# Two fused stages in an AdaLN block: gather, second norm and attention's prologue; grouped route, experts and output

## The edit

In the first stage the gather, the residual, the norm, the projections and the rope are in attention's own block. Batch 0 goes first through gather, norm and projection alone; the other batches of the norm are placed between the pieces of the prologue, on all engines. The gathered rows lie in the softmax buffers. The 1 MB of attention's weights is loaded in the same block.

In the second stage, route, experts and output are one block. Gate and up run 33 chunks ahead of down, with their products in a ring of 36. The first 28 chunks are multiplied on GpSimd while VectorE routes. The routing weights are no longer spread by a matmul from three bf16 parts: they are transposed in fp32, stored in DRAM, and loaded back broadcast over 64 partitions each, 2.1 MB a batch in four transfers, into two buffers; batch b's load waits until the products of batch b - 2 are done. VectorE multiplies in place in the ring, and each batch's output is transposed and stored when it is done.

```diff
-EARLY = 2
+EARLY = 28
...
+        PTS = sb("PT", [P, 20, T])
+        PT = [[PTS[:, 5 * i + u, :] for u in range(5)] for i in range(4)]
+        gtok = PTS[:, 10:18, :].rearrange("p b (k d) -> p (b k) d", d=P)
+        sq = [PTS[:, 18 + i, :] for i in range(2)]
...
+        def pe_tokens(pe, b):
+            pe.wait_ge(weighted_ready, 4 * b + 4)
+            if b >= 1:
+                pe.wait_ge(x_ready, b)
+            for k in range(4):
+                last = nc.tensor.transpose(psS[0][:, k * P:(k + 1) * P], gtok[:, 4 * b + k, :], ident)
+            last.then_inc(gps_ready, 1)
+        def pe_center(pe, b):
+            pe.wait_ge(x_ready, b + 1)
+            if b >= 1:
+                pe.wait_ge(copied, b)
+            nc.tensor.matmul(psS[1][:, :], center, tile(xT, b), start=True, stop=True).then_inc(xc_ready, 1)
+        def pe_variance(pe, b):
+            pe.wait_ge(sq_ready, b + 1)
+            if b >= 1:
+                pe.wait_ge(sd_ready, b)
+            for k in range(4):
+                last = nc.tensor.matmul(psO[:, k:k + 1], sq[b % 2][:, k * P:(k + 1) * P], mean, start=True, stop=True)
+            last.then_inc(var_ready, 1)
+        def pe_rows(pe, b):
+            pe.wait_ge(rs_ready, b + 1)
+            if b >= 1:
+                pe.wait_ge(scaled, b)
+            for k in range(4):
+                at = 4 * b + k
+                last = nc.tensor.matmul(psS[2][:, k * P:(k + 1) * P], rs[:, at:at + 1].to_broadcast([P, P]), ident, start=True, stop=True)
+            last.then_inc(rb_ready, 1)
+        def act_weights(act, b):
+            act.wait_ge(gathered[b], 64)
+            for at in range(4 * b, 4 * b + 4):
+                nc.scalar.activation(gtok[:, at, :], gtok[:, at, :], ACT.Copy, scale=cw[:, at:at + 1]).then_inc(weighted_ready, 1)
+        def act_square(act, b):
+            act.wait_ge(copied, b + 1)
+            if b >= 2:
+                act.wait_ge(var_ready, b - 1)
+            nc.scalar.activation(sq[b % 2][:, :], tile(hT, b), ACT.Square).then_inc(sq_ready, 1)
+        def act_deviation(act, b):
+            act.wait_ge(var_ready, b + 1)
+            nc.scalar.activation(four(sd, b), psO[:, 0:4], ACT.Sqrt, bias=eps).then_inc(sd_ready, 1)
+        def act_shift(act, b):
+            act.wait_ge(scaled, b + 1)
+            nc.scalar.activation(tile(hT, b), tile(hT, b), ACT.Identity, bias=shift(b)).then_inc(h_ready, 1)
+        def dve_residual(dve, b):
+            dve.wait_ge(gps_ready, b + 1)
+            nc.vector.scalar_tensor_tensor(tile(xT, b), psS[0][:, :], moe_gate(b), tile(xT, b), ALU.mult, ALU.add).then_inc(x_ready, 1)
+        def dve_centered(dve, b):
+            dve.wait_ge(xc_ready, b + 1)
+            nc.vector.tensor_copy(tile(hT, b), psS[1][:, :]).then_inc(copied, 1)
+        def dve_reciprocal(dve, b):
+            dve.wait_ge(sd_ready, b + 1)
+            nc.vector.reciprocal(four(rs, b), four(sd, b)).then_inc(rs_ready, 1)
+        def dve_scale(dve, b):
+            dve.wait_ge(rb_ready, b + 1)
+            dve.wait_ge(sq_ready, b + 1)
+            nc.vector.scalar_tensor_tensor(tile(hT, b), tile(hT, b), scale(b), psS[2][:, :], ALU.mult, ALU.mult).then_inc(scaled, 1)
+        def pool_gather(pool, first, last):
+            for at in range(first, last):
+                nc.gpsimd.indirect_dma_start(gtok[:, at, :], None, results, bass.IndirectOffsetOnAxis(ap=gather_at[:, at:at + 1], axis=0)
+                                             ).then_inc(gathered[at // 4], 16)
+        def pe_lead(pe, n):
+            if n < B:
+                pe_tokens(pe, n)
+            if 1 <= n - 1 < B:
+                pe_center(pe, n - 1)
+            if 1 <= n - 2 < B:
+                pe_variance(pe, n - 2)
+            if 1 <= n - 3 < B:
+                pe_rows(pe, n - 3)
...
+                sp.dma_start(W3[:, :], pack3).then_inc(fetched, 16)
...
-                pe.wait_ge(act_init, 2)
-                for n, (b, name) in enumerate([(b, name) for b in range(2) for name in PRO]):
-                    pe_use(pe, name, n or None, b, 0)
-                pe.wait_ge(hb_ready, 1)
+                pe_tokens(pe, 0)
+                pe_center(pe, 0)
+                pe_variance(pe, 0)
+                pe_rows(pe, 0)
+                pe_tokens(pe, 1)
+                pe.wait_ge(fetched, 16)
+                pe.wait_ge(h_ready, 1)
+                for n, name in enumerate(PRO):
+                    pe_use(pe, name, n or None, 0, 0)
+                for n in range(2, 6):
+                    pe_lead(pe, n)
+                pe.wait_ge(h_ready, 2)
+                for n, name in enumerate(PRO):
+                    pe_use(pe, name, n + 4, 1, 0)
+                pe.wait_ge(act_copy, 3)
                 pe_use(pe, "V", 8, 0, 0)
+                for n in range(6, B):
+                    pe_lead(pe, n)
                 pe.sem_inc(PV_done, 1)
                 pe.wait_ge(st_loaded[0], LOADS)
                 pe_maxima(pe, 0, 0, 0, 0, NG)
                 pe.wait_ge(m_step, 5)
                 pe_use(pe, "MA", 9, 0, 0)
+                for n in range(B, B + 3):
+                    pe_lead(pe, n)
                 pe_maxima(pe, NG, 0, 1, 0, NG)
                 pe.wait_ge(m_step, 10)
                 pe_use(pe, "MB", 10, 0, 0)
                 pe.wait_ge(m_loaded[0], 16)
                 pe.wait_ge(ones_loaded, 32)
...
+                pool_gather(pool, 0, 16)
+                pool_rope(pool, 0, 0, 0, 2)
+                pool_gather(pool, 16, 18)
+                pool_rope(pool, 0, 0, 1, 2)
+                pool_gather(pool, 18, 20)
+                pool_rope(pool, 0, 0, 2, 2)
+                pool_rope(pool, 0, 1, 0, 4)
+                pool_gather(pool, 20, 22)
+                pool_rope(pool, 0, 1, 1, 4)
+                pool_gather(pool, 22, 24)
+                pool_rope(pool, 0, 1, 2, 4)
...
+                pool_gather(pool, 24, NT)
+                for x in range(2):
+                    for step in range(3):
+                        pool_rope(pool, 1, x, step, 2 * x + 6)
...
+    CHUNKS = B * FC
+    RING = 36
+    LAG = 33
+    COPIES = 27
...
+        HU = sb("HU", [P, RING, T])
+        CB = [sb(f"CB{i}", [P, RC, T]) for i in range(2)]
+        SG, UC = ([sb(f"{n}{i}", [P, T]) for i in range(2)] for n in ("SG", "UC"))
...
+                pe_queue(pe, "L", 0)
...
+                for i in range(END):
+                    if i == COPIES:
+                        for b in range(B):
+                            pe_queue(pe, "CP", b)
+                    if i < CHUNKS:
+                        b, c = divmod(i, FC)
+                        if i >= 2:
+                            pe.wait_ge(SG_ready, i - 1)
+                        nc.tensor.matmul(psG[i % 2][:, :], w("gate_w")[:, c * P:(c + 1) * P], batch(hT, b), start=True, stop=True).then_inc(G_ready, 1)
+                        if 2 <= i < EARLY + 2:
+                            pe.wait_ge(UC_ready, i - 1)
+                        elif i >= 2:
+                            pe.wait_ge(HU_ready, i - EARLY - 1)
+                        nc.tensor.matmul(psU[i % 2][:, :], w("up_w")[:, c * P:(c + 1) * P], batch(hT, b), start=True, stop=True).then_inc(U_ready, 1)
+                    n = i - LAG
+                    if 0 <= n < CHUNKS:
+                        b, c = divmod(n, FC)
+                        if c == 0 and b >= 2:
+                            pe.wait_ge(x_done, b - 1)
+                        if c < RC:
+                            pe.wait_ge(HC_ready, routed(n) + 1)
+                        else:
+                            wait_product(pe, n)
+                        nc.tensor.matmul(psY[b % 2][:, :], w("down_w")[:, c * P:(c + 1) * P], HU[:, n % RING, :],
+                                         start=c == 0, stop=c == FC - 1).then_inc(D_done, 1)
+                    if i in OUT_AT:
+                        pe_queue(pe, "OUT", OUT_AT[i])
...
+                act_queue(act, "L", 0)
+                for i in range(END):
+                    if i == COPIES:
+                        for b in range(B):
+                            act_queue(act, "CP", b)
+                    if i < CHUNKS:
+                        act.wait_ge(G_ready, i + 1)
+                        if i >= 2:
+                            wait_product(act, i - 2)
+                        nc.scalar.activation(SG[i % 2][:, :], psG[i % 2][:, :], ACT.Silu).then_inc(SG_ready, 1)
+                        if i < EARLY:
+                            act.wait_ge(U_ready, i + 1)
+                            nc.scalar.copy(UC[i % 2][:, :], psU[i % 2][:, :]).then_inc(UC_ready, 1)
+                    if i in OUT_AT:
+                        act_queue(act, "OUT", OUT_AT[i])
...
+                for i in range(EARLY):
+                    pool.wait_ge(SG_ready, i + 1)
+                    pool.wait_ge(UC_ready, i + 1)
+                    nc.gpsimd.tensor_tensor(HU[:, i, :], SG[i % 2][:, :], UC[i % 2][:, :], ALU.mult).then_inc(HE_ready, 1)
...
```

(156 more changed lines are left out.)

230 lines of the change are left out of this document (65 added, 165 removed).

## What the kernel has to compute

```python
# end of layer 0: each token fetches its expert's row, weighted
gathered = yf[jnp.minimum(slot, E * capacity - 1)]
out_flat = jnp.where(valid[:, None], gathered, 0.0) * combine_w[:, None]
# layer 1: q, k = _rope(...); causal softmax(q k^T / sqrt(8)) v; W_o
# layer 1 experts: 16 routed of width 64 in 4 groups (2 groups, then 4 experts, are kept), and a shared one of width 128
h = jax.nn.silu(g) * u
yo = jnp.einsum('tei,ehi->teh', h, down_w)
combine = jnp.zeros((T, E), tw.dtype).at[jnp.arange(T)[:, None], tidx].add(tw)
routed = jnp.einsum('te,teh->th', combine, yo)
```

## Where the time went without the edit

| what | value |
|---|---|
| time, median of 3 runs | 2022.4 us (2019.75 to 2032.22) |
| profiled execution, its own time | 2020.08 us |
| span of the profiled execution | 2018.4 us |
| TensorE busy | 1609.6 us (80%) |
| VectorE busy | 1350.4 us (67%) |
| ScalarE busy | 1008.6 us (50%) |
| GpSimd busy | 995.3 us (49%) |
| mean granted TensorE clock | 0.879 of full |
| moved by DMA | 145.41 MB |

### One profiled run, no edit

One profiled execution on the slowest core, in us unless ns is written; L12 is line 12 of the kernel. 1 busy time (PEld: TensorE's weight loads), 2 busy tenths in 40 slices (PEclk: granted clock), 3 DMA queues, 4 the chain that ended last, 5 costly groups with the idle time before them and its releaser, 6 DMA issues. The chain is left out here.

```text
span 2018.4 us, 23347 instructions
## 1 busy us (share of the span) xinstructions
PE 1609.6 (80%) x7291; PEld 726.9 (36%) x7291; DVE 1350.4 (67%) x1529; ACT 1008.6 (50%) x1641; POOL 995.3 (49%) x524
## 2 busy tenths in 40 slices
PE   7778878778878877865919646788898889879998
PEld 5222222222222222211717533354454444633333
DVE  3089999999999999997522113566666564384444
ACT  3577776777777777762304223144444455451121
POOL 1179999999999999997251253011111100050000
PEclk8988999998998898878859856599998889989999
DMA  3143444333344444431033212332222330100001
GB/s 143 29 112 96 102 105 103 95 100 96 99 105 105 105 105 105 101 100 37 5 89 91 74 37 68 93 80 61 55 67 63 81 81 3 47 1 0 0 0 42
DMA packets 78636, 145.41 MB, mean 72 GB/s; under 512 B 10214, under 2 KB 40782, under 8 KB 76854
## 3 DMA queue, kind: packets, MB, share of 16 engines
q1 hardware_dynamic: 75350, 134.98, 25.8%
q0 software_dynamic: 3216, 9.51, 1.4%
HBM read 87.27 MB, written 23.53 MB: 55 GB/s over the span
## 5 line engine op out<-in xcount | busy, mean ns | idle before, releaser
L614 POOL TENSOR_TENSOR PR<-H,CS 128x1024 f32<-128x1024 f32 x256 | 598.3, 2364 | 40.5 <-DVE H L590 20.6
L590 DVE TENSOR_TENSOR_SCAN H<-DA,X 128x1024 f32<-128x1024 f32 x192 | 431.0, 2272 | 0.0
L484 PE MATMUL psY<-PR,fold 128*64 128x512 f32 x1024 | 295.7, 672 | 6.3 <-POOL PR L614 6.3
L578 DVE TENSOR_TENSOR X<-DU,psB 128x1024 f32<-128x1024 f32 x192 | 235.7, 1228 | 58.6 <-DMA DU<-ab 36.4
L1322 ACT ACTIVATE a_PT<-a_psS 128x512 f32<-128x512 f32 x320 | 181.3, 601 | 156.8 <-PE a_psS L1226 153.1
L1369 DVE TENSOR_REDUCE a_MX<-a_psM 128x1 f32<-128x384 f32 (+3 forms) x352 | 206.4, 635 | 72.7 <-PE a_psM L1241 71.5
L566 ACT ACTIVATE DA<-DT,negA 128x511 f32<-128x511 f32 x384 | 249.5, 710 | 1.1
L1240 PE MATMUL a_psM<-a_kst,a_qst 72*128 72x512 bf16 (+3 forms) x512 | 148.8, 338 | 25.1 <-DMA a_kst<-scratch_k 14.4
L1225 PE MATMUL a_psS<-a_qst,a_kst 75*128 75x512 bf16 (+3 forms) x512 | 141.3, 324 | 16.5 <-DMA a_qst<-m_scratch 15.3
L625 POOL TENSOR_TENSOR XS<-DU,BS 128x1024 f32<-128x1024 f32 x64 | 150.9, 2358 | 0.0
L590 DVE TENSOR_TENSOR_SCAN H<-X,XS 128x1024 f32<-128x1024 f32 x64 | 146.1, 2283 | 3.7 <-POOL XS L625 3.4
(11 more groups left out here) (268 smaller groups left out, 2689.7 us busy)
## 6 DMA issues: line engine op xcount, KB each, us to landing
CS<-c_rows SPq DMA_DIRECT2D x128, 256.0 KB, 4.0
DT<-W SPq DMA_DIRECT2D x64, 256.0 KB, 4.3
DU<-ab SPq DMA_DIRECT2D x64, 256.0 KB, 4.0
BS<-c_rows SPq DMA_DIRECT2D x64, 256.0 KB, 4.3
scratch_q<-a_partsq SPq DMA_DIRECT2D x24, 384.0 KB, 3.3
a_qst<-scratch_q SPq DMA_DIRECT2D x8, 1152.0 KB
a_kst<-scratch_k SPq DMA_DIRECT2D x24, 384.0 KB
scratch_k<-a_partsk SPq DMA_DIRECT2D x8, 384.0 KB, 4.6
```

What stands on the lines that cost most here:

```text
L484: last = nc.tensor.matmul(psY[h * HP:(h + 1) * HP, n % 2 * T:(n % 2 + 1) * T], fold[:, :], chunk(PR[n % 4], h), start=False, stop=n >= NS - 2)
L578: nc.vector.tensor_tensor(both(X[s % 2][:, :]), DU[p][:, at:at + 2, :], psB[:, :].unsqueeze(1).to_broadcast([P, 2, T]), ALU.mult).then_inc ...
L590: nc.vector.tensor_tensor_scan(H[s % 4][:, :], decay, x, 0.0, ALU.mult, ALU.add).then_inc(scan_done, 1)
L614: nc.gpsimd.tensor_tensor(both(PR[s % 4][:, :]), both(H[s % 4][:, :]), CS[q % 2][:, s // 2 % 2, :].unsqueeze(1).to_broadcast([P, 2, T]), A ...
```

## Timing with the edit

The edit saved 3.2% of the run time.

| | before | after |
|---|---|---|
| time, median of 4 runs each | 2025.8 us (2019.75 to 2032.22) | 1962.3 us (1958.82 to 1965.7) |
| span of the profiled execution | 2018.4 us | 1957.1 us |
| TensorE, VectorE, ScalarE, GpSimd busy | 80, 67, 50, 49% | 80, 68, 52, 52% |
| moved by DMA | 145.41 MB | 162.49 MB |

The ratio is 0.9684, 95% interval 0.9654 to 0.9715: 63.5 us faster. The 17 MB more are the broadcast routing weights. One execution of a later run took 5042.7 us, against 1998.6 to 2019.1 us in its three others, and is left out of that run's ratio.

A forecast was written before the change was run, and what follows sets the result against it. Bounds taken: latency chains from the gather to attention's first maxima, and TensorE in the grouped stage. From 2022 us, 44 us for the front and 35 for the grouped stage gave 1943 us, 8 times in 10 between 1912 and 1978.

The forecast's parts named there:

- the front: From the gather to attention's first maxima: batch 0 going first saves 54 us, less 10 given back, about 44 us.
- the grouped stage: Route, experts and output, paced by TensorE: cheaper chunks and more of them under the route, ending at 1983 instead of 2018, 35 us saved.
- its surcharges: Time added after the matmuls' end at 1955 us: 8 transposes, 4 first load, 6 last output, 5 for each last load.
- The pace of 2.58 us a chunk: Experts' gate, up and down: without spreading matmul and per-chunk handshake, a chunk takes 2.58 us instead of 3.09.
- Eight us were set aside for the transposes of the routing weights: After the route: 8 us added to the end for the routing weights' transposes.
- 4 for their first load: After the route: 4 us added for the wait on the routing weights' first load.
- 10 for the last two loads: Last batches, only down left: 9.5 us of chunks cover loads of 15 to 20, so 5 us for each of two.
- 6 for the last output: End of the kernel: 6 us added for the last output.
- the 40 us from batch 0's h (its normed input) to the first maxima: Attention's prologue: 40 us pass as before, so with h ready at 1175 us the first maxima can start near 1215.
- some 10 us: Between attention's maxima: the last gathers and other batches' norm steps sit there and give back some 10 us.
- The way to a slower kernel, broadcast loads at 55 GB/s: Routing weights' loads, 16.8 MB: each batch waits 38 us, kernel about 2095 us; any slower outcome had chance 0.03.
- That transfers overlap better when queued together: Last broadcast loads: queued together they overlap better, so only 5 us is lost for each of the last two.

The follow-up runs named there:

- the fused front alone: The kernel before with only the new attention stage (gather, norm and prologue in attention's block), its route, experts and output unchanged: 0.9899 of the kernel before.

## Afterwards

### Why the prediction held in sum and missed in its two terms

1943 us were forecast and 1962.3 measured. The sum held because two errors offset each other in part, and that is luck: of 79 us foreseen 44 were to come from the front and 35 from the grouped stage; the traces show 18 and 47.

The main cause of the gain is the grouped stage, which TensorE bounds before and after. Alone it made the kernel 0.9791 of what it was, while the fused front alone gave 0.9899. The stage fell from 251.5 to 204.5 us: TensorE has 35 us less to do there and stands idle 12 us less. About 33 us of the 47 are the 64 bf16 matmuls that spread the routing weights. In the kernel before, a chunk with one of them took 3.09 us where gate, up and down alone take 2.58, and TensorE had no idle time from 1843 to 2005 us, where 48 of them run; 0.51 us each makes 33, an estimate. With 88 such matmuls put back as dead work, two to a chunk, the stage took 33.6 us more, so TensorE pays for them in full. Some 8 us of the whole are the ten further chunks under the route: with 18 instead of 28 the stage took 7.8 us more in the trace, though the timed runs (0.9685 of the kernel before, against 0.9684) do not show it. The remaining 6 us were not isolated; the output stage of 12.4 us that now hides behind the chunks, and the 43 us behind the route's GpSimd products (1800 to 1843 us) in which TensorE had a mean granted clock of 0.76 before, belong to them by the traces.

The grouped stage was undersized by 12 us, 10 of them in its surcharges, not in its mechanism. The pace of 2.58 us a chunk, foreseen from dropping the spreading matmul and a handshake, came true exactly; as TensorE was never idle from 1843 to 2005 us, no handshake was left to save, and the matmul is the whole of the 0.51 us. Eight us were set aside for the transposes of the routing weights, and 5.5 were lost; 4 for their first load, and none was lost; 10 for the last two loads, and TensorE lost 4.5, while DMA moved 143 GB/s; 6 for the last output, and it took 4.9. Left out were the other batches' output transposes, about 3 us.

The front was oversized: the failing step is the 40 us from batch 0's h (its normed input) to the first maxima, taken over from the kernel before. It took 62.3. Batch 0's h itself was ready 11.8 us after its residual, as said (12), and the "some 10 us" given back between the halves of the maxima came true at 11.2. The step assumed that the other batches' norm stands between the maxima. In the engines' program order much of it stands ahead of them: TensorE reaches the first maxima behind norm steps of batches 1 to 7, each passing from TensorE to VectorE to ScalarE and back, and behind the projections of batch 1. In the windows view of that stretch, from h to the maxima, and of the gap between the halves of the maxima:

```profile
1182.30:1243.70 61.40, 39.27 (x136) 24.14 (x137) 18.61 (x30) 17.62 (x49) 27.54 (x27) 0.68 0.33 81
1257.80:1270.10 12.30, 11.27 (x46) 9.71 (x47) 3.00 (x7) 3.10 (x6) 0.00 (x0) 0.50 0.70 166
```

TensorE is busy 39 of 61 us at a mean granted clock of 0.68. Between the halves it is busy 11.3 of 12.3 us at 0.50, the 1.2 GHz level: there the centering matmul of batch 7's norm took 2.08 us in the trace, against 1.02 for batch 6's at 2.4 GHz (1240.5 to 1243.5 us, clock 1.00). With the norm of six batches left out (and the gathers kept) attention's loop began 18.0 us earlier, so the landing of the last gathers is not the bound: the first maxima came 11.1 us earlier, the gap between the halves shrank by 11.2, and 4.4 were lost behind it.

The 26 us missing are these: 2.6 by which the first residual stands later behind the first gather, 22.3 from h to the first maxima, and 1.2 more than the 10 between the halves. Of the 22.3, leaving the norm out gave back 11. The other 11 are batch 0's rope by the traces. From its h to the store of its parts took 16 us before (attention's start at 1229 us to the store) and 32 after:

```profile
1245.13 1.62 SPq L1449 DMA_DIRECT2D scratch_q<-a_partsq  x3
```

With the norm left out it still took 26, and the first maxima then waited last for the stack that is loaded behind that store. Putting the rope first in the changed kernel brought the store forward by 14 us and the loop by nothing, as the norm then ended last. The two chains are nearly equal in length, so shortening one alone gains little; no run shortened both to the end. Moving the norm of two batches from ahead of the first maxima to behind them, with the rope first, made the loop start 17 us later: the gap between the halves lengthened by 15 us and the first maxima gained only 1.6, in part because the granted clock over batch 1's projections was 0.50 in that run (1.00 with the rope first alone).

The way to a slower kernel, broadcast loads at 55 GB/s, did not come: over the last 27 us DMA moved 143 GB/s, and the chunks hid all loads but the last two. That transfers overlap better when queued together stood on no row; 143 GB/s is the upper end of the 105 to 143 reckoned with.

### What to carry to other kernels

Where one engine is busy throughout a stage, price what is taken from it by the pace of the trace with and without it: here a bf16 matmul alone between fp32 ones cost 0.51 us, a second beside it 0.22, and an average over the pair would have been wrong for either. Where a stage is a chain across engines, merging it into the next stage does not remove the chain: what is placed ahead of the critical step in the engines' program order is paid there, in work and in waits. Look for the second longest chain too, as it is the bound once the first is gone: here batch 0's store allowed the first maxima only 5 us before the norm did. Two errors of a sum can hide each other; compare stage by stage before trusting the mechanism.

### What the runs showed of the hardware

A VectorE product of two SBUF tensors of 128x512 fp32 (in the kernel with only 18 chunks made under the route) took 1.67 us while GpSimd multiplied alongside, and 0.69 us once GpSimd had ended; VectorE's reductions, with one such input, took 0.69 us in both. The Trainium skill, page SBUF — State Buffer, section SBUF: two separate sides, says that a VectorE operation with two SBUF inputs and a GpSimd operation that reads SBUF hold the ports that they share for a whole instruction, and the other waits; the trace agrees, with 0.98 us more to this product beside GpSimd products of 1.27 us. Not every such product lost as much: in the changed kernel another took 0.93 us on average. So the work that GpSimd took over under the route was not free: the route ended 5.5 us earlier with ten products fewer (one trace each).
